# A delta-rule network on one core: the keys' stage with its convolution as diagonal matrices

## The chip, the cores and the metric

The kernel runs on one core of a Trainium2 chip, in one launch. Its time is the median device time in microseconds (us). The engines are named as in the profile: PE is TensorE, DVE is VectorE, ACT is ScalarE, POOL is GpSimd, and SP is SyncE, whose queue issues the DMA transfers.

## The reference, cut to what matters

A network of two layers on `x` of 4 batches x 512 tokens x 256. Each layer is a gated delta rule (16 key heads, 32 value heads, head size 128) and a feed-forward part (experts in layer 0, weights by a table in layer 1), both with a layer norm ahead. What bears on the change is how the keys are made:

```
mixed = x @ W_qkv
xp = pad(mixed, 3 zero tokens in front)
conv = sum(xp[:, i:i + T] * conv_w[:, i] for i in range(4))
q, k, v = split(silu(conv))
k = k * rsqrt(sum(k * k) + 1e-6)
for each token t, in order:
    S = S * exp(g[t])
    S = S + k[t] (outer) (v[t] - k[t] . S) * beta[t]
    o[t] = q[t] . S
```

## The kernel before

`build` runs, for each of the two layers, a layer norm with the gates, `key_blocks` (the keys' stage), `delta_attention` and the feed-forward part. The stages stand one after the other, with a barrier of all engines between them. The delta rule is computed in chunks of 128 tokens. Within a chunk a triangular system is solved, whose matrix holds the products of the chunk's keys with each other. `key_blocks` computes, for all heads ahead of `delta_attention`, the keys, these products, and the inverses of the 32x32 blocks on the matrices' diagonal. `delta_attention` loads all three from DRAM.

The work of `key_blocks` is cut into 64 **slots**: slot q is head h = q // 4 and chunk c = q % 4, for all four batches together, so 512 columns. Each engine's program is written out by hand, and they meet at semaphores.

- **TensorE** (L382 to 410). The convolution over 4 taps is folded into the weights: `wf` = weights x taps, for each tap. For one slot there are 2 halves of the input size x 4 taps x 3 terms = 24 matmuls of 128x512 (L404) into `pk`, which has two buffers. The three terms are high x high, high x low and low x high: each float32 operand is split into a rounded high part and the low part that is left. Behind the projection of slot q come the `products` of slot q - 1 (L388), one for each batch.
- **ScalarE** (L413 to 477). The silu of `pk` gives the keys `kT` (L463). The products are copied from PSUM (L428) and, by `copy_own`, once more by blocks: four copies of 32 partitions (L432) bring the 32x32 diagonal blocks into `own`. Between slots stand `split` (the high part of the folded weights, L418), `transpose_blocks` (L450) and `spread_gains` (the decay of each token, spread over a block, L442).
- **VectorE** (L480 to 550). `fold` (L485) and `low_part` (L490) make the weights of a head. `prepare` transposes the blocks of one head to **lanes** (L505): afterwards each of the 128 partitions holds one whole 32x32 block, as 1024 columns. It then makes norms (L508, L510), the decay of every pair by a scan (L518), multiplies (L521), negates transposed into `T` (L523) and sets the diagonal to one (L526). Then the blocks of a group of heads are solved together, in 30 pairs of steps (L546, L549). The groups are written in a table.
- **SyncE** (L331 to 379). It loads weights and taps four heads ahead, stores each slot's keys and products, and for each group its inverses `T` and their transposes.

```python
GROUPED = (2, 3, 3, 3, 2, 2, 1)
...
for k in range(KD):
    for i in range(TAPS):
        at = slice(c * P + i, (c + 1) * P + i)
        for n, (wt, xt) in enumerate(terms):
```

## Time and profile before

| what | value |
|---|---|
| three executions | 5302.17, 5293.13, 5298.67 us (median 5298.67) |
| the profiled execution | 5298.91 us, its span 5297.0 us |
| PE busy | 4837.2 us, 91% of the span |
| PEld (weight load) busy | 4035.7 us, 76% |
| DVE busy | 3898.5 us, 74% |
| ACT busy | 3021.6 us, 57% |
| POOL busy | 848.2 us, 16% |
| DMA | 397.17 MB, 75 GB/s on the mean |
| granted TensorE clock | 0.96 of full speed |

The span is the time from the first to the last instruction of the profile. The shares are means over stages with different limits, so they don't tell what one stage costs. The profile's chain of work that ended last stands at 21% for PE and 8% for ACT, with at most 5% on one line.

### The profile page before, as it was taken

How to read it: one execution, taken by the hardware profiler on the slowest of the kernel's cores; microseconds unless marked ns; L12 is line 12 of the kernel's file. 1: busy time of each engine (PE TensorE's matmuls, PEld its weight loads, DVE VectorE, ACT ScalarE, POOL GpSimd, SP SyncE). 2: the span in 40 equal slices, each digit the busy share in tenths (PEclk: the TensorE clock that was granted, in tenths of full speed). 3: DMA queues.
4: the chain of work that ended last, by engine and by line, in shares of the span. 5: the costliest groups of instructions: out<-in, count | busy, mean ns of one | idle time of the engine just before them, and what ended most of it. 6: DMA issues, size and time to landing. Idle time of an engine off the chain costs nothing. (4 is left out here: it accounts for less than half of the span.)

```text
span 5297.0 us, 92532 instructions
## 1 busy us (share of the span) xinstructions
PE 4837.2 (91%) x33236; PEld 4035.7 (76%) x33236; DVE 3898.5 (74%) x7398; ACT 3021.6 (57%) x9830; POOL 848.2 (16%) x868
## 2 busy tenths in 40 slices
PE   5999966999999999999969989399999999999998
PEld 3577745888888888888845877288888888888887
DVE  6836896777777777777742488877777777777776
ACT  1134435667767667776621444266666666666665
POOL 0000001222222222222200000022222222222222
PEclk7999988999999999999979999699999999999999
DMA  1022322222222222222200233222222222222221
GB/s 53 25 86 105 119 103 79 72 72 75 76 70 79 66 75 76 70 75 81 59 28 25 103 111 116 98 64 71 75 72 74 76 68 75 76 70 79 67 75 59
DMA packets 481681, 397.17 MB, mean 75 GB/s; under 512 B 302280, under 2 KB 377592, under 8 KB 480782
## 3 DMA queue, kind: packets, MB, share of 16 engines
q1 hardware_dynamic: 481230, 391.29, 24.4%
q8 instruction: 267, 4.37, 0.3%
q14 instruction: 184, 1.51, 0.1%
HBM read 287.79 MB, written 103.38 MB: 74 GB/s over the span
## 5 line engine op out<-in xcount | busy, mean ns | idle before, releaser
L1113 DVE SCALAR_TENSOR_TENSOR conv_l<-mix_l,taps_l,conv_l 128x512 f32<-128x512 f32 x1152 | 924.4, 803 | 357.7 <-ACT conv_l L949 330.5
L758 PE MATMUL pj_l<-x_high,w_high_l 128*128 128x512 f32 x1280 | 587.3, 459 | 160.2 <-ACT w_high_l L958 160.2
L1305 POOL TENSOR_TENSOR fac_l<-den_l,powers 128x4 f32<-128x4 f32 x256 | 257.7, 1007 | 1849.0 <-DVE den_l L1220 1846.2
L758 PE MATMUL pj_l<-x_high,w_low_l 128*128 128x512 f32 x1280 | 516.8, 404 | 0.0
L758 PE MATMUL pj_l<-x_low,w_high_l 128*128 128x512 f32 x1280 | 512.1, 400 | 0.0
L923 PE MATMUL gb_l<-wo_l,gT_l 128*128 128x256 f32 x2048 | 482.0, 384 | 0.0
L404 PE MATMUL pk_l<-x_high,wf_high_l 128*128 128x512 f32 x1024 | 425.2, 415 | 20.9 <-DVE wf_low_l L490 20.9
L1081 ACT ACTIVATE Z_l<-gb_l 128x128 f32<-128x128 f32 x1024 | 266.7, 290 | 306.7 <-PE gb_l L914 305.9
L923 PEld LDWEIGHTS gb_l<-wo_l,gT_l 128*128 128x128 f32 x2048 | 371.2, 190 | 72.9 <-ACT Z_l L1081 31.6
L1230 DVE SCALAR_TENSOR_TENSOR x<-gb_l,fac_l,x 128x256 f32<-128x256 f32 x1024 | 412.9, 476 | 10.1
L758 PEld LDWEIGHTS pj_l<-x_high,w_high_l 128*128 128x128 f32 x1280 | 241.3, 189 | 230.0 <-ACT w_high_l L958 160.5
L404 PE MATMUL pk_l<-x_high,wf_low_l 128*128 128x512 f32 x1024 | 411.9, 402 | 0.0
L404 PE MATMUL pk_l<-x_low,wf_high_l 128*128 128x512 f32 x1024 | 410.9, 401 | 0.0
L1072 ACT ACTIVATE y_l<-gb_l 128x512 f32<-128x512 f32 x256 | 152.8, 597 | 385.5 <-PE gb_l L887 382.8
L948 ACT ACTIVATE mix_l<-pj_l 128x512 f32<-128x512 f32 x384 | 238.3, 620 | 176.6 <-PE pj_l L758 171.7
L758 PEld LDWEIGHTS pj_l<-x_high,w_low_l 128*128 128x128 f32 x1280 | 241.4, 189 | 87.8 <-issue 25.3
L1152 DVE TENSOR_TENSOR_SCAN decay_l<-rows_l,diag_b_l 128x512 f32<-128x512 f32 x256 | 299.8, 1212 | 0.0
L1000 ACT ACTIVATE vn_l<-kk_l,ncol_l 128x128 f32<-128x128 f32 x1024 | 284.1, 441 | 16.7 <-PE kk_l L798 16.7
L1272 POOL TENSOR_TENSOR ncol_l<-n_l,powers 128x4 f32<-128x4 f32 x128 | 130.2, 1017 | 999.8 <-DVE n_l L1121 999.8
L949 ACT ACTIVATE conv_l<-pj_l,taps_l 128x512 f32<-128x512 f32 x384 | 274.5, 715 | 0.0
L758 PEld LDWEIGHTS pj_l<-x_low,w_high_l 128*128 128x128 f32 x1280 | 242.7, 190 | 35.9
L887 PE MATMUL gb_l<-vn_l,X_l 128*128 128x128 f32 x2048 | 256.9, 278 | 12.0 <-DVE vn_l L1198 12.0
(189 smaller groups left out, 10983.6 us busy)
## 6 DMA issues: line engine op xcount, KB each, us to landing
rows_l<-rows_dram SPq DMA_DIRECT2D x128, 1024.0 KB, 5.6
k_dram<-kT_l SPq DMA_DIRECT2D x128, 256.0 KB, 2.0
kk_dram<-key_kkS_l SPq DMA_DIRECT2D x128, 256.0 KB, 2.0
kq_l<-k_dram SPq DMA_DIRECT2D x128, 256.0 KB, 3.3
kkS_l<-kk_dram SPq DMA_DIRECT2D x128, 256.0 KB, 5.8
w_raw_l<-in_wx SPq DMA_DIRECT2D x32, 640.0 KB
t_dram<-lane_t_l SPq DMA_DIRECT2D x6, 1536.0 KB, 7.0
key_taps_l<-in_ktaps SPq DMA_DIRECT2D x32, 256.0 KB, 3.7
```

What stands on the lines that cost most here:

```text
L404: ins = nc.tensor.matmul(pk[:, q % 2, :], wt[:, h % RING, k, i, :], xt[:, k, :, at], start=(k == 0 and i == 0 and n == 0), stop=(k == KD - ...
L758: ins = nc.tensor.matmul(pj_bank(c, t), wt[:, k, t, :], xt[:, k, :, at], start=(k == 0 and n == 0), stop=(k == KD - 1 and n == 2))
L887: ins = nc.tensor.matmul(gb[:, 0, g, bank(b)], X[:, g, bank(b)], rhs[:, g, bank(b)], start=True, stop=True)
L923: ins = nc.tensor.matmul(gb[:, b // 2, g, (b % 2) * DIM:(b % 2 + 1) * DIM], gT[:, g, bank(b)], wo[:, g, :], start=True, stop=True)
L948: nc.scalar.activation(mix[:, t, :, HALO:], by4(pj_bank(c, t)), ACT.Copy)
L949: nc.scalar.activation(conv[:, t, :], pj_bank(c, t), ACT.Copy, scale=taps[:, h, t, HALO:HALO + 1]).then_inc(pj_read, 1)
L1000: ins = nc.scalar.activation(vn[:, g, bank(b)], kk[:, g, bank(b)], ACT.Copy, scale=ncol[:, b:b + 1])
L1081: ins = nc.scalar.activation(Z[:, g, bank(b)], gb[:, 0, g, bank(b)], ACT.Square, accum_out=ss_o[:, g, b:b + 1])
L1113: ins = nc.vector.scalar_tensor_tensor(out, mix[:, t, :, i:i + P], wt(i), out, ALU.mult, ALU.add)
L1152: nc.vector.tensor_tensor_scan(decay[:, g, :], rows[:, c % 2, g, 0, :], diag_b[:, g, :], 0.0, ALU.mult, ALU.add).then_inc(decay_ok, 1)
L1230: nc.vector.scalar_tensor_tensor(xt, gb[:, b // 2, g, (b % 2) * DIM:(b % 2 + 1) * DIM], fac[:, g, b:b + 1], xt, ALU.mult, ALU.add).then_in ...
L1305: nc.gpsimd.tensor_tensor(fac[:, g, :], den[:, g, :], m.powers[:, 1, :], ALU.pow).then_inc(fac_ok[g], 1)
```

## The change

Only `key_blocks` is changed, and the layout of its taps.

- **Convolution behind the projection.** The weights hold no taps now. The projection of a slot is 6 matmuls into `pk` (three buffers). ScalarE keeps its high part (`keep_high`), VectorE its low part (`keep_low`), both in SBUF with three columns ahead of each head's tokens. The convolution is 12 matmuls, 4 taps x 3 terms, whose stationary operand is a diagonal matrix of one tap for 128 channels (`convolve`, into `pc`). ScalarE makes the diagonals out of an identity, eight a head (`tap_diagonals`). TensorE's order becomes: projection of slot q, convolution of q - 2, products of q - 3.
- **Blocks to lanes by DMA.** `copy_own` and VectorE's transpose are gone. Behind each slot's products SyncE issues eight stores, each a 32x32 block of four batches, into a new DRAM buffer `own_dram` that is laid out by lanes, and behind a head's last slot one load of its 128 lanes (`load_lanes`).
- **Groups** are now one head, seven times two, and one. Norms, scan and multiplication take a whole group at once. The negation moves to ScalarE (`negate`, one a head), and VectorE waits for it (`negated`).
- **Low parts between steps.** `keep_until` puts VectorE's low parts of the next group's slots between the solve steps of this one, at fixed places.

VectorE, the preparation of a group; `lane_k` holds the blocks, `lane_t` the inverses. Before, for one head:

```order
L505 STREAM_TRANSPOSE lane_k_l<-own_l 128x1024
L508 TENSOR_SCALAR lane_n_l<-lane_k_l 128x32
L510 RECIPROCAL lane_rn_l<-lane_n_l 128x32
L514 TENSOR_TENSOR lane_diag_l<-lane_rn_l,lane_beta_l 128x32
L518 SCALAR_TENSOR_TENSOR lane_decay_l<-gains_l,lane_diag_l 128x1024
L521 TENSOR_TENSOR lane_k_l<-lane_k_l,lane_decay_l 128x1024
L523 TENSOR_SCALAR lane_t_l<-lane_k_l 128x1024
L526 MEMSET lane_t_l 128x32
```

In the change, for a group of two heads:

```order
L555 TENSOR_TENSOR p_low_l<-pk_l,p_high_l 128x4x128
L591 TENSOR_SCALAR lane_n_l<-lane_k_l 128x64
L593 RECIPROCAL lane_rn_l<-lane_n_l 128x64
L595 TENSOR_TENSOR lane_diag_l<-lane_rn_l,lane_beta_l 128x2x32
L600 SCALAR_TENSOR_TENSOR lane_decay_l<-gains_l,lane_diag_l 128x2048
L555 TENSOR_TENSOR p_low_l<-pk_l,p_high_l 128x4x128
L604 TENSOR_TENSOR lane_k_l<-lane_k_l,lane_decay_l 128x2048
L555 TENSOR_TENSOR p_low_l<-pk_l,p_high_l 128x4x128
L607 MEMSET lane_t_l 128x2x32
L615 TENSOR_TENSOR lane_step_l<-lane_k_l,lane_t_l 128x2x30
L618 TENSOR_TENSOR lane_t_l<-lane_t_l,lane_step_l 128x2x30
```

The transpose and the negation are gone, eight instructions a head have become six a group, and low parts of slots stand between scan, multiplication and the MEMSET of the diagonal.

ScalarE, behind the last head of a group. Before, the end of that slot and the next one (`lane_k` is not touched; `gains` are spread between them):

```order
L428 ACTIVATE key_kkS_l<-key_kk_l 128x512
L432 ACTIVATE own_l<-key_kk_l 32x256 x4
L442 ACTIVATE gains_l<-gain_l 128x1024 x3
L463 ACTIVATE kT_l<-pk_l 128x512
L428 ACTIVATE key_kkS_l<-key_kk_l 128x512
L432 ACTIVATE own_l<-key_kk_l 32x256 x4
```

In the change, the iterations five and six slots behind the group's last head, with what each row waits for:

```order
L469 ACTIVATE p_high_l<-pk_l 128x4x128 [waits k_mm_l0]
L477 ACTIVATE kT_l<-pc_l 128x512 [waits k_out_odd_l0,key_kk_mm_l0,key_conv_mm_l0]
L483 ACTIVATE key_kkS_l<-key_kk_l 128x512 [waits kk_out_even_l0,key_kk_mm_l0]
L497 ACTIVATE lane_t_l<-lane_k_l 128x1024 [waits tt_ok_l0,t_out_even_l0,prep_l0]
L469 ACTIVATE p_high_l<-pk_l 128x4x128 [waits k_mm_l0]
L477 ACTIVATE kT_l<-pc_l 128x512 [waits k_out_even_l0,key_kk_mm_l0,key_conv_mm_l0]
L483 ACTIVATE key_kkS_l<-key_kk_l 128x512 [waits kk_out_odd_l0,key_kk_mm_l0]
L461 ACTIVATE tap_high_l<-eye,key_taps_high_l 128x128 [waits key_conv_mm_l0]
L461 ACTIVATE tap_low_l<-eye,key_taps_low_l 128x128
L461 ACTIVATE tap_high_l<-eye,key_taps_high_l 128x128
L461 ACTIVATE tap_low_l<-eye,key_taps_low_l 128x128
L497 ACTIVATE lane_t_l<-lane_k_l 128x1024 [waits tt_ok_l0,t_out_even_l0,prep_l0]
```

The two rows on `lane_t` are the negations of the group's two heads. The second stands behind a high part, a silu, a copy of products and four diagonals.

SyncE, slot by slot. Before, with the weights of a later head:

```order
L368 DMA k_dram<-kT_l 128x512
L351 DMA kk_dram<-key_kkS_l 128x512
L335 DMA wk_l<-in_wk 128x256
L336 DMA key_taps_l<-in_ktaps 128x512
L368 DMA k_dram<-kT_l 128x512
```

In the change, the last slots of a head:

```order
L386 DMA k_dram<-kT_l 128x512 [waits k_silu_l0]
L353 DMA kk_dram<-key_kkS_l 128x512 [waits key_kk_copied_l0]
L359 DMA own_dram<-key_kkS_l 32x4x32 x8
L386 DMA k_dram<-kT_l 128x512 [waits k_silu_l0]
L353 DMA kk_dram<-key_kkS_l 128x512 [waits key_kk_copied_l0]
L359 DMA own_dram<-key_kkS_l 32x4x32 x8
L386 DMA k_dram<-kT_l 128x512 [waits k_silu_l0]
L353 DMA kk_dram<-key_kkS_l 128x512 [waits key_kk_copied_l0]
L359 DMA own_dram<-key_kkS_l 32x4x32 x8
L367 DMA lane_k_l<-own_dram 128x1024 [waits kk_out_odd_l0,kk_out_even_l0]
L386 DMA k_dram<-kT_l 128x512 [waits k_silu_l0]
```

Eight stores stand behind each store of products now, and the load of the lanes stands behind those of the head's last slot.

The diff, cut to its core:

```diff
-    PREP = 7
-    SCANNED = 4
+    PREP = 5
     SLOTS = KHEADS * CHUNKS
-    RING = 4
-    WAITING = 5
-    GROUPED = (2, 3, 3, 3, 2, 2, 1)
+    RING = 3
+    LANED = 6
+    GROUPED = (1,) + (2,) * 7 + (1,)
     MOST = max(GROUPED)
+    STORES = 1 + QUADS * GROUPS
...
-        taps = sb("key_taps", [P, RING, TAPS, P])
+        taps = sb("key_taps", [P, KHEADS, TAPS])
+        taps_high = sb("key_taps_high", [P, KHEADS, TAPS], F32R)
+        taps_low = sb("key_taps_low", [P, KHEADS, TAPS])
         wk = sb("wk", [P, RING, KD, P])
-        wf = sb("wf", [P, 2, KD, TAPS, P])
-        wf_high = sb("wf_high", [P, RING, KD, TAPS, P], F32R)
-        wf_low = sb("wf_low", [P, RING, KD, TAPS, P], F32R)
+        wk_high = sb("wk_high", [P, 2, KD, P], F32R)
+        wk_low = sb("wk_low", [P, 2, KD, P], F32R)
+        tap_high = sb("tap_high", [P, 2, TAPS, P], F32R)
+        tap_low = sb("tap_low", [P, 2, TAPS, P], F32R)
+        p_high = sb("p_high", [P, 2, BATCH, HALO + SEQ], F32R)
+        p_low = sb("p_low", [P, 2, BATCH, HALO + SEQ], F32R)
...
-        pk = ps("pk", [P, 2, WIDE])
+        pk = ps("pk", [P, 3, WIDE])
+        pc = ps("pc", [P, 2, WIDE])
...
+        ring_of = lambda h: (h + 1) % LANED
...
                     sp.dma_start(m.kk_dram[L][h, c], kkS[:, q % 2, :]).then_inc(kk_out[q % 2], 16)
+                    for r in range(QUADS):
+                        rows = slice(r * QUAD, (r + 1) * QUAD)
+                        own = by4(kkS[rows, q % 2, :])[:, :, rows]
+                        for g in range(GROUPS):
+                            lane = r * QUAD + (c * GROUPS + g) * BATCH
+                            sp.dma_start(m.own_dram[L][h, lane:lane + BATCH].rearrange("b i j -> i b j"),
+                                         own).then_inc(kk_out[q % 2], 16)
+
+                def load_lanes(h):
+                    for par in range(2):
+                        sp.wait_ge(kk_out[par], 16 * STORES * (h + 1) * CHUNKS // 2)
+                    if h >= LANED:
+                        sp.wait_ge(solve, STEPS * (group_of[h - LANED] + 1))
+                    sp.dma_start(K[:, ring_of(h), :, :], m.own_dram[L][h]).then_inc(lane_in[ring_of(h)], 16)
...
-                for q in range(SLOTS):
+                for q in range(SLOTS + 1):
                     h, c = divmod(q, CHUNKS)
                     if c == 2 and h + RING < KHEADS:
                         load_weights(h + RING)
                     if c == 2 and h - 1 in last_of[1:]:
                         store_blocks(last_of.index(h - 1) - 1)
-                    sp.wait_ge(k_silu, q + 1)
-                    sp.dma_start(m.k_dram[L][h, c], kT[:, q % 2, :]).then_inc(k_out[q % 2], 16)
+                    if q < SLOTS:
+                        sp.wait_ge(k_silu, q + 1)
+                        sp.dma_start(m.k_dram[L][h, c], kT[:, q % 2, :]).then_inc(k_out[q % 2], 16)
                     if q >= 1:
                         store_products(q - 1)
-                store_products(SLOTS - 1)
+                    if q >= 1 and c == 0:
+                        load_lanes(h - 1)
...
+                def project(q):
+                    h, c = divmod(q, CHUNKS)
+                    if c == 0:
+                        pe.wait_ge(wk_high_ok, h + 1)
+                        pe.wait_ge(wk_low_ok, h + 1)
+                    if q >= 3:
+                        pe.wait_ge(low_ok, q - 2)
+                    at = slice(HALO + c * P, HALO + (c + 1) * P)
+                    terms = ((wk_high, m.x_high), (wk_high, m.x_low), (wk_low, m.x_high))
+                    for k in range(KD):
+                        for n, (wt, xt) in enumerate(terms):
+                            ins = nc.tensor.matmul(pk[:, q % 3, :], wt[:, h % 2, k, :], xt[:, k, :, at],
+                                                   start=(k == 0 and n == 0), stop=(k == KD - 1 and n == 2))
+                    ins.then_inc(k_mm, 1)
+
+                def convolve(q):
+                    h, c = divmod(q, CHUNKS)
+                    pe.wait_ge(low_ok, q + 1)
+                    if c == 0:
+                        pe.wait_ge(diag_ok, 2 * TAPS * (h + 1))
+                    if q >= 2:
+                        pe.wait_ge(k_silu, q - 1)
+                    terms = ((tap_high, p_high), (tap_low, p_high), (tap_high, p_low))
+                    for i in range(TAPS):
+                        for n, (wt, pt) in enumerate(terms):
+                            ins = nc.tensor.matmul(pc[:, q % 2, :], wt[:, h % 2, i, :],
+                                                   pt[:, h % 2, :, c * P + i:(c + 1) * P + i],
+                                                   start=(i == 0 and n == 0), stop=(i == TAPS - 1 and n == 2))
+                    ins.then_inc(c_mm, 1)
...
+                        pe.wait_ge(kk_cp, q - 1)
...
-                            at = slice(c * P + i, (c + 1) * P + i)
-                            for n, (wt, xt) in enumerate(terms):
...
+                for q in range(SLOTS + 3):
+                    if q < SLOTS:
+                        project(q)
+                    if 2 <= q < SLOTS + 2:
+                        convolve(q - 2)
+                    if q >= 3:
+                        products(q - 3)
...
+                def tap_diagonals(h, some):
+                    if h >= 2:
+                        act.wait_ge(c_mm, CHUNKS * (h - 1))
+                    for i in some:
+                        for src, dst in ((taps_high[:, :, :].bitcast(F32), tap_high), (taps_low[:, :, :], tap_low)):
+                            nc.scalar.activation(dst[:, h % 2, i, :], eye, ACT.Copy,
+                                                 scale=src[:, h, i:i + 1]).then_inc(diag_ok, 1)
...
+                def keep_high(q):
...
+                    nc.scalar.activation(p_high[:, h % 2, :, HALO + c * P:HALO + (c + 1) * P], by4(pk[:, q % 3, :]),
+                                         ACT.Copy).then_inc(high_ok, 1)
...
-                    by_b = kk[:, q % 2, :].rearrange("p (b n) -> p b n", b=BATCH)
-                    for r in range(QUADS):
-                        rows = slice(r * QUAD, (r + 1) * QUAD)
-                        nc.scalar.activation(own[rows, h % WAITING, c, :, :, :], bcast(by_b[rows, :, rows], 1, GROUPS),
-                                             ACT.Copy).then_inc(own_cp, 1)
...
+                def negate(k, n):
+                    act.wait_ge(prep, PREP * (k + 1))
+                    if k >= 2:
+                        act.wait_ge(t_out[k % 2], 16 * (k // 2))
+                        act.wait_ge(tt_ok, k - 1)
+                    nc.scalar.activation(T[:, k % 2, n, :, :], K[:, ring_of(first_of[k] + n), :, :].rearrange(
+                        "p j i -> p i j"), ACT.Copy, scale=-1.0).then_inc(negated, 1)
...
+                for q in range(SLOTS + 3):
                     h, c = divmod(q, CHUNKS)
-                    act.wait_ge(k_mm, q + 1)
-                    if q >= 2:
-                        act.wait_ge(kk_mm, q - 1)
-                        act.wait_ge(k_out[q % 2], 16 * (q // 2))
-                    nc.scalar.activation(kT[:, q % 2, :], pk[:, q % 2, :], ACT.Silu).then_inc(k_silu, 1)
-                    if q >= 1:
-                        copy_own(q - 1)
-                    if h - 1 in last_of:
-                        k = last_of.index(h - 1)
-                        if c == 1:
-                            for n in folded_at(k):
-                                split(n)
-                        if c == 2 and k >= 1:
+                    if q < SLOTS:
+                        keep_high(q)
+                    if 2 <= q < SLOTS + 2:
+                        silu(q - 2)
+                    if q >= 3:
+                        copy_products(q - 3)
+                    if c == 0 and 1 <= h < KHEADS - 1:
+                        weights_high(h + 1)
+                    if c >= 2 and 1 <= h < KHEADS - 1:
+                        tap_diagonals(h + 1, range(2 * c - 4, 2 * c - 2))
+                    for k in range(len(GROUPED) - 1):
+                        start = CHUNKS * (last_of[k] + 1)
+                        if q == start + 3 and k >= 1:
                             transpose_blocks(k - 1)
-                        if c == 3 and k + 1 < len(GROUPED):
-                            spread_gains(k + 1)
-                copy_own(SLOTS - 1)
+                        if q == start + 4 and k + 2 < len(GROUPED):
+                            spread_gains(k + 2)
+                        for n in range(GROUPED[k]):
+                            if q == start + 5 + n:
+                                negate(k, n)
...
-                    nc.vector.transpose(flat(K[:, n, :, :]), own[:, h % WAITING, :, :, :, :].rearrange(
-                        "p c g b j -> p j (c g b)")).then_inc(laned, 1)
...
+                def keep_low(q):
+                    h, c = divmod(q, CHUNKS)
+                    dve.wait_ge(high_ok, q + 1)
+                    at = slice(HALO + c * P, HALO + (c + 1) * P)
+                    nc.vector.tensor_tensor(p_low[:, h % 2, :, at], by4(pk[:, q % 3, :]),
+                                            p_high[:, h % 2, :, at].bitcast(F32), ALU.subtract).then_inc(low_ok, 1)
+                    if c == 1 and 1 <= h < KHEADS - 1:
+                        weights_low(h + 1)
+
+                kept = 0
+
+                def keep_until(n):
+                    nonlocal kept
+                    while kept < min(n, SLOTS):
+                        keep_low(kept)
+                        kept += 1
...
+                for k, size in enumerate(GROUPED):
+                    before = CHUNKS * (last_of[k] + 1) + 3
+                    after = before + CHUNKS * GROUPED[min(k + 1, len(GROUPED) - 1)]
+                    keep_until(before)
+                    for n in range(size):
+                        h = first_of[k] + n
+                        dve.wait_ge(lane_in[ring_of(h)], 16 * (h // LANED + 1))
...
-                    nc.vector.tensor_scalar(t, K[:, n, :, :].rearrange("p j i -> p i j"), -1.0, None,
-                                            ALU.mult).then_inc(prep, 1)
...
+                    keep_until(before + 1)
+                    dve.wait_ge(prep, PREP * k + 4)
+                    nc.vector.tensor_tensor(Kk, Kk, decay[:, 0:size, :, :], ALU.mult).then_inc(prep, 1)
+                    keep_until(before + 2)
+                    dve.wait_ge(negated, last_of[k] + 1)
+                    nc.vector.memset(diagonal(t), 1.0).then_inc(unit, 1)
...
+                        keep_until(before + 2 + (after - before - 2) * j // (QUAD - 2))
```

## Rows read from the trace of the kernel before

**Rows 1.** Table of stretches: us, then busy us (instructions) by engine, clock, DMA
```profile
283.00:822.00 539.00, 430.88 (x2048) 352.67 (x2048) 390.39 (x584) 228.69 (x433) 0.00 (x0) 0.90 0.29 103
2884.00:3424.00 540.00, 430.99 (x2048) 352.78 (x2048) 391.56 (x586) 227.50 (x432) 0.00 (x0) 0.90 0.29 103
756.00:822.00 66.00, 0.00 (x0) 0.00 (x0) 55.63 (x123) 5.80 (x3) 0.00 (x0) 0.50 0.12 42
```

**Rows 2.** Order of time, ScalarE, then TensorE: start, us, engine, line, operation, [idle before]
```profile
312.16 0.60 ACT L463 ACTIVATE kT_l<-pk_l 128x512 f32<-128x512 f32 x1 [3.63 <-PE pk_l L404]
...
318.73 0.60 ACT L463 ACTIVATE kT_l<-pk_l 128x512 f32<-128x512 f32 x1 [3.63 <-PE pk_l L404]
...
313.33 0.40 PE L404 MATMUL pk_l<-x_high,wf_low_l 128*128 128x512 f32 x1
313.57 0.40 PE L404 MATMUL pk_l<-x_high,wf_high_l 128*128 128x512 f32 x1
```

**Rows 3.** Order of time, VectorE, preparation of three-head groups
```profile
445.93 2.07 DVE L505 STREAM_TRANSPOSE lane_k_l<-own_l 128x1024 f32<-128x1024 f32 x1
...
448.90 2.29 DVE L518 TENSOR_TENSOR_SCAN lane_decay_l<-gains_l,lane_diag_l 128x1024 f32<-128x1024 f32 x1
...
533.55 2.06 DVE L505 STREAM_TRANSPOSE lane_k_l<-own_l 128x1024 f32<-128x1024 f32 x1
```

**Rows 4.** Order of time, ScalarE and TensorE, one wait and what follows
```profile
466.59 2.95 ACT L442 ACTIVATE gains_l<-gain_l 128x1024 f32<-128x1024 f32 x3 [12.64 <-DVE lane_decay_l L518]
...
470.22 2.08 PE L388 MATMUL key_kk_l<-kT_l 128*128 128x128 f32 x8 [6.92 <-ACT kT_l L463]
...
472.52 0.63 PE L404 MATMUL pk_l<-x_low,wf_high_l 128*128 128x512 f32 x1
```

**Rows 5.** Order of time, first issue of the stage, then VectorE's last two groups
```profile
283.89 0.37 SPq L335 DMA_DIRECT2D wk_l<-in_wk  x1
...
753.93 0.22 DVE L546 TENSOR_TENSOR lane_step_l<-lane_k_l,lane_t_l 128x60 f32<-128x60 f32 x1
...
776.86 0.60 DVE L546 TENSOR_TENSOR lane_step_l<-lane_k_l,lane_t_l 128x420 f32<-128x420 f32 x1
...
785.97 0.22 DVE L549 TENSOR_TENSOR lane_t_l<-lane_t_l,lane_step_l 128x60 f32<-128x60 f32 x1
...
793.82 0.19 DVE L546 TENSOR_TENSOR lane_step_l<-lane_k_l,lane_t_l 128x30 f32<-128x30 f32 x1
...
815.53 0.19 DVE L549 TENSOR_TENSOR lane_t_l<-lane_t_l,lane_step_l 128x30 f32<-128x30 f32 x1
```

**Rows 6.** Groups of instructions, VectorE, 283 to 822 us: busy us, mean ns, idle before
```profile
L521 DVE TENSOR_TENSOR lane_k_l<-lane_k_l,lane_decay_l 128x1024 f32<-128x1024 f32 x16 | 19.6, 1225 | 0.5
L490 DVE TENSOR_TENSOR wf_low_l<-wf_l,wf_high_l 128x1024 fp32r<-128x1024 f32 x16 | 19.4, 1222 | 22.3 <-ACT wf_high_l L418 22.3
```

**Rows 7.** Groups of instructions, VectorE, whole span
```profile
L1168 DVE TENSOR_TENSOR ap_l<-kk_l,decay_l 128x512 f32<-128x512 f32 x256 | 163.0, 674 | 0.0
```

**Rows 8.** ScalarE: order of time, two rows; groups of instructions, whole span
```profile
296.84 1.99 ACT L442 ACTIVATE gains_l<-gain_l 128x1024 f32<-128x1024 f32 x2
...
970.69 2.45 ACT L1012 ACTIVATE ke_l<-ktok_l,decay_l 128x128 f32<-128x128 f32 x8
...
L450 ACT ACTIVATE lane_tt_l<-lane_t_l 128x1024 f32<-128x1024 f32 x32 | 64.7, 2080 | 114.3 <-DVE lane_t_l L549 114.1
```

**Rows 9.** DMA issues: out<-in, count, KB each, median us from issue to landing
```profile
kk_dram<-key_kkS_l SPq DMA_DIRECT2D x128, 256.0 KB, 2.0
...
Te_l<-t_dram SPq DMA_DIRECT2D x256, 32.0 KB, 1.8
...
t_dram<-lane_t_l SPq DMA_DIRECT2D x2, 512.0 KB, 2.6
```

**Rows 10.** SyncE's queue: order of time, one issue; one line's issues, ns min/median/max
```profile
950.32 0.45 SPq L700 DMA_DIRECT2D Xd_l<-tt_dram  x1
...
L128 SPq DMA_DIRECT2D lane_dram<-beta_rows_l x8: 589/590/591, 69.7 to 2745.4; - x8
```

More of the change, by code:

```diff
@@ L452, in transpose_blocks @@
                     ins.then_inc(tt_ok, 1)
-                for h in range(RING):
-                    split(h)
+                act.wait_ge(taps_in, 16)
+                nc.scalar.activation(taps_high[:, :, :], taps[:, :, :], ACT.Copy).then_inc(taps_ok, 1)
+                weights_high(0)
+                act.wait_ge(taps_ok, 2)
+                tap_diagonals(0, range(TAPS))
+                weights_high(1)
+                tap_diagonals(1, range(TAPS))
+                act.wait_ge(lanes_in, 16 * 2 * QUADS)
@@ L1616, in build @@
                      for L in range(2)]
+        m.own_dram = [nc.dram_tensor(f"own_dram{L}", (KHEADS, P, QUAD, QUAD), F32, kind="Internal").ap()
+                      for L in range(2)]
         m.t_dram = [nc.dram_tensor(f"t_dram{L}", (KHEADS, P, QUAD, QUAD), F32, kind="Internal").ap()
```

182 lines of the change are left out of this document (73 added, 109 removed).

## The prediction, made before the changed kernel ran

> **What bounds the kernel now.** I looked first at the page's chain of work: it is spread over all stages and no line carries more than a few per cent of it, so the limit has to be read stage by stage. Next the table by stretches [rows 1]: Keys' stage stands twice, 283 to 822 us and 2884 to 3424 us, equally long and equally busy, and only these two are touched. In the first row VectorE is busy for 390 of 539 us and TensorE for 431; in the last row TensorE has nothing for 66 us while VectorE works. So two engines share the limit: TensorE until its last product, then VectorE.
>
> The order of time says how they couple. ScalarE's silus, at 312.16 and 318.73, are 6.57 us apart and each waited 3.6 us for TensorE [rows 2]: that is a slot of 24 projection matmuls, whose starts are 0.236 us apart, and the products, which therefore take 6.57 - 5.66 = 0.91 us. VectorE begins to prepare the three-head groups at 445.93 and 533.55 [rows 3], 87.6 us for three heads, **29.2 us a head**. And TensorE once waits 6.92 us for ScalarE, which had itself waited 12.64 us for VectorE's scan [rows 4]; after that the first matmuls take 0.63 us instead of 0.40, the lower clock (1.2 GHz). The stage runs from the first weight load at 283.89 to the last solve step's end at 815.72 [rows 5]: **531.8 us**.
>
> **The change, part by part.** All is worked out for layer 0 and doubled.
>
> *TensorE.* A slot has 6 + 12 = 18 matmuls of 128x512 instead of 24: 18 x 0.236 + 0.91 = 5.16 us, 1.41 less, or 90 us in 64 slots. Little of it reaches the end: the new slot needs a low part from VectorE before its taps, and VectorE makes them at fixed places between its own steps.
>
> *VectorE.* Gone are, for each head, a low part and an as large fold (1.22 each [rows 6]), the 32x32 transpose (2.07 [rows 3]) and the negation, which is of the size of the multiplication beside it (1.2 [rows 6]): 5.7 x 16 = 91 us. Added are 64 low parts from PSUM; the nearest row, 128x512 from PSUM, takes 0.67 us [rows 7], of which I count 0.62 between starts: 40 us; and 16 weight low parts, a quarter as wide as the old ones, estimated at 0.42: 7 us. Nine groups instead of seven: a two-head solve takes 786.19 - 753.93 = 32.3 us and a one-head solve 815.72 - 793.82 = 21.9 [rows 5], so a group costs 11.5 us beside its heads, two groups 23. Net: 91 - 47 - 23 = 21 us less work.
>
> *ScalarE.* The four 32x256 copies of a slot go; a high part of the silu's size (0.60 [rows 2]), eight 128x128 diagonals a head (0.31 us each, 8 in 2.45 [rows 8]) and the negation as a transposed copy (2.08, as the transposed copies of T [rows 8]) come. It has room, but what counts is where in its order the negations stand.
>
> *The new waits.* (a) VectorE keeps low parts s+3 and s+4 (s is the slot behind the group's last head) and then waits for `negated`. ScalarE's second negation stands at its iteration s+6, behind the high part of s+6, silu, the copy of the products of s+3 and four diagonals. From the start of the preparation: norms 1.15 (0.9 for one head, the scan 2.29 [rows 3]), scan of two heads 4.4, low part 0.65 (6.2); convolution 12 x 0.236 + 0.1 = 2.9, products 0.91, projection 1.42, convolution 2.83, products 0.91 (15.2); hand-over and copy 0.9, diagonals 1.2, negation 2.1 (**19.4 us**). VectorE by itself would be ready at 1.15 + 4.4 + 0.62 + 2.35 (multiplication of two heads [rows 6]) + 0.62 = 9.2, so it idles 10.2 us in each of seven groups. (b) VectorE waits for the lanes to land. The last head's products need low part s, which is kept before step 21 of the solve; behind it VectorE has ten step pairs (9.3 us, 776.86 to 786.19 [rows 5]), two low parts and a weight part, 11.0. The path: convolution 2.83, products 0.91, copy 0.9, nine store issues, landing 2.0, one 512 KB transfer 2.6 [rows 9]. The issues: behind another one an issue takes 0.45 us [rows 10] and some hundredths pass between two; I take 0.36 + 8 x 0.47 = 4.1. Sum 13.4, so the wait is about 2.5 us.
>
> *A group of two then takes* 9.2 + 10.2 + 0.2 (unit diagonal) + 32.3 + 6 x 0.62 + 2 x 0.42 + 2.5 = **59.0 us**, 29.5 a head: no better than the 29.2 of now. What is left are the edges.
>
> - Start: four loads instead of eight ahead of the lane loads, about 1.9 us less; ScalarE lays out gains from 296.84 on [rows 8], 12.95 after the start, now 11.0; three heads of gains 3.0, table load 1.3, high and low part 1.3: 16.6. Then 4 projections, 5 convolutions and 4 products (5.7 + 14.2 + 3.6) make 40.1, and the lane path 0.9 + 4.1 + 2.0 + 2.6 makes **49.7 us**.
> - First group to second: 8 slots x 5.16 = 41.3, and about 2 of TensorE's wait for a low part: **93 us**.
> - Six periods of 59.0: **447 us**.
> - The last pair without later low parts: 8.6 + 10 + 0.2 + 32.3 = 51: **498 us**.
> - The last head: 4.5 + 2.1 + 0.1 + 21.9 = 28.6: **526.7 us**.
>
> Against 531.8 that is 5.1 us less a stage, 10.2 in all. The profiled execution took 5298.9 us (span 5297.0, 1.9 around it), 0.2 from the median of 5298.67; 5298.9 - 10.2 = 5288.7, and I say **5288**. A measurement of this kernel tells 0.2%, 10.6 us, from no change, so the forecast lies on that line.
>
> *Costs that no row shows.* The own-block stores write 1024 pieces of 128 bytes a slot; no row has small writes. Loads of such pieces (`Te_l`, 256 of them, 32 KB) land in 1.8 us [rows 9]; so I take the stores at 2.0. Lower end: every issue 0.36 from start to start takes 8 x 0.11 = 0.9 off wait (b) in seven groups and off the start, 8 us a stage (5272); low parts and diagonals 0.05 cheaper each give 0.6 a group, 4 a stage (5264); landing and lane load together 1 us shorter, 7 a stage (5250). Upper end: the rival below.
> The Trainium skill ("DMA: Bandwidth & Descriptors", Specifications) says that below 512 bytes the DMA engine does a read-modify-write, which speaks against these stores; it gives no price for one. By the row the sum stays at 5288; where the rule bites, it becomes that of the second rival.
>
> *The clock.* TensorE idles about 3 us and then 7 us in each group. The wait of 6.92 us was followed by some slower matmuls: the products took 2.08 us, some 1.1 over their usual time, and the first projection matmul 0.63, 0.23 more than usual [rows 4]; three such make it 1.8 us in all. Behind the long wait TensorE has slack (VectorE gives a low part every 6.1 us against 5.16), so I charge nothing; were it 1 us a group, 14 in all, and up to 25 if the short waits did it too, since those lie in chain (a).
>
> **The rivals.**
> 1. *Forecast*, 5275 to 5300: the two waits eat what the shorter slots give. For it: both waits follow from the order of the rows on ScalarE and SyncE, whatever the exact prices. Chance 0.52.
> 2. *The stores bind (slower)*. Place: SyncE's nine issues behind each slot's products, and the lane load that waits for them. A store whose shape is changed on the way (`lane_dram`) takes 0.59 to issue even alone [rows 10]; at 0.63 from start to start SyncE needs 0.36 + 0.36 + 8 x 0.63 = 5.8 us a slot against TensorE's 5.16: 12 slots x 0.64 = 8 us before the second group, and 8 x 0.16 = 1.3 us a group on (b), 9: 17 a stage, **5322**. Dear pieces do the same: there are 64 an engine in a slot. It decides once SyncE or the DMA engines need 5.16 us a slot, that is 0.55 us from store to store or 81 ns a piece. For it: a `Te_l` load, 16 pieces an engine, lands in 1.8 us [rows 9], which only says under 112 ns a piece. Against it: the 0.45 us of the small loads. The lower clock in chain (a) would come to 5310. Chance 0.26.
> 3. *Cheap stores and no clock loss*: 5250 to 5270. Chance 0.15.
> 4. *The negations are in time*. If wait (a) is not there, 10.2 x 7 x 2 = 143 us go: about **5145**. Against it stands the program's order: the second negation cannot be earlier than TensorE's second convolution. Chance 0.05. The rest, 0.02, for what I have missed.
>
> **How the numbers follow.** The forecast is that of case 1. Of its 0.52 about 0.27 lies below 5288.3 (faster by over 0.2%), 0.24 within and 0.01 above; with cases 3 and 4 faster is 0.47. Of case 2, 0.02 lies within and 0.24 above; what I have missed (0.02) I count as slower. That makes 0.26 for same and 0.27 for slower. The range runs from case 3 to the dearer end of case 2, 5245 to 5340; case 1 alone has 5275 to 5300.
>
> **What would show it.** Right: the low-part rows stand in the solve every 5 or so steps; VectorE idles about 10 us ahead of the MEMSET on `lane_t`, released by ScalarE, in seven groups, and 2 to 3 us ahead of the norms, released by the lane load; preparations stand 59 us apart; the first begins 50 us after the first load; a free slot is 5.2 us; TensorE's end moves little. Wrong: an idle of under 5 us ahead of that MEMSET (case 4), issue times of the own-block stores over 0.55 us or lane loads that wait over 5 us (case 2), low parts well over 0.7 us, or a stage outside 518 to 550 us.

## The result: 0.57% more time, where 0.2% less had been forecast

The changed kernel takes 5326.0 us (median; 5323.35 to 5331.34), the kernel before 5295.9 beside it. The ratio is 1.0057, with a 95% interval of 1.004 to 1.0074. So it is **slower**, by 30 us, where I had said 5288 and put 0.27 on that side. The time lies within my range, near the second rival's 5322, but that rival has to be judged by its mechanism and not by its number.

The profiled execution took 5323.89 us, its span is 5322.1. The page's busy times went down or stayed all the same: PE 4719.7 us (4837.2 before), DVE 3835.8 (3898.5), ACT 3022.0 (3021.6). Less work and more time means waiting. The table of stretches answers to [rows 1]; the columns are the same:

```profile
283.00:831.00 548.00, 373.23 (x1664) 298.54 (x1664) 358.10 (x681) 229.38 (x386) 0.00 (x0) 0.84 0.43 124
2898.00:3443.00 545.00, 369.46 (x1664) 295.20 (x1664) 358.63 (x682) 226.76 (x385) 0.00 (x0) 0.85 0.42 123
756.00:831.00 75.00, 7.18 (x28) 5.89 (x28) 56.64 (x128) 13.02 (x9) 0.00 (x0) 0.55 0.21 67
```

In the first row VectorE is busy for 358 of 548 us and TensorE for 373, where they had 390 of 539 and 431: neither limits the stage by its work now. The stage runs from the issue of the first weight load at 282.59 to the last solve step's end at 827.99, 545.4 us against 531.8, and in layer 1 543.3 against 531.6. These 13.6 and 11.7 us account for the 25.1 us by which the span grew.

Where VectorE stands still is told by two lines of the program, over both layers: the MEMSET on the unit diagonal, and the first norm of a group. The indented rows say what ended the idle time ahead of the line, how many us it was in all, and how many times.

```profile
L607 DVE MEMSET lane_t_l<- x18: 85/112/112, 342.7 to 3420.2; 128x64 f32 x14, 128x32 f32 x4
...
  ACT lane_t_l L497: 181.2, 18
...
L591 DVE TENSOR_SCALAR lane_n_l<-lane_k_l x18: 180/218/225, 330.7 to 3413.7; 128x64 f32<-128x64 f32 x14, 128x32 f32<-128x32 f32 x4
...
  DMA lane_k_l<-own_dram: 101.7, 16
```

That is **181.2 us** behind ScalarE's negations and **101.7 us** behind the lane loads, 283 us in all. Of the 101.7 us, 26.2 lie ahead of the first preparation of each layer and 20.8 ahead of the second. The twelve later waits are 3.7 to 5.6 us each. One group of two in order of time, VectorE:

```profile
495.95 0.68 DVE L555 TENSOR_TENSOR p_low_l<-pk_l,p_high_l 128x512 fp32r<-128x512 f32 x1
502.03 0.22 DVE L591 TENSOR_SCALAR lane_n_l<-lane_k_l 128x64 f32<-128x64 f32 x1 [5.40 <-DMA lane_k_l<-own_dram]
...
503.18 4.42 DVE L600 TENSOR_TENSOR_SCAN lane_decay_l<-gains_l,lane_diag_l 128x2048 f32<-128x2048 f32 x1
507.52 0.67 DVE L555 TENSOR_TENSOR p_low_l<-pk_l,p_high_l 128x512 fp32r<-128x512 f32 x1
508.10 2.28 DVE L604 TENSOR_TENSOR lane_k_l<-lane_k_l,lane_decay_l 128x2048 f32<-128x2048 f32 x1
510.30 0.68 DVE L555 TENSOR_TENSOR p_low_l<-pk_l,p_high_l 128x512 fp32r<-128x512 f32 x1
522.76 0.11 DVE L607 MEMSET lane_t_l<- 128x64 f32 x1 [11.78 <-ACT lane_t_l L497]
```

From 510.98 to 522.76 it waits for this, on ScalarE:

```profile
513.00 0.60 ACT L477 ACTIVATE kT_l<-pc_l 128x512 f32<-128x512 f32 x1
513.89 0.60 ACT L483 ACTIVATE key_kkS_l<-key_kk_l 128x512 f32<-128x512 f32 x1 [0.29 <-PE key_kk_l L436]
514.39 2.09 ACT L497 ACTIVATE lane_t_l<-lane_k_l 128x1024 f32<-128x1024 f32 x1
516.35 0.60 ACT L469 ACTIVATE p_high_l<-pk_l 128x512 fp32r<-128x512 f32 x1
518.16 0.60 ACT L477 ACTIVATE kT_l<-pc_l 128x512 f32<-128x512 f32 x1 [1.20 <-PE pc_l L426]
519.05 0.60 ACT L483 ACTIVATE key_kkS_l<-key_kk_l 128x512 f32<-128x512 f32 x1 [0.29 <-PE key_kk_l L436]
519.54 0.39 ACT L461 ACTIVATE tap_high_l<-eye,key_taps_high_l 128x128 fp32r<-128x128 f32 x1
...
520.71 1.92 ACT L497 ACTIVATE lane_t_l<-lane_k_l 128x1024 f32<-128x1024 f32 x1
```

The first negation starts at 514.39. The second stands behind the silu, the copy and the four diagonals of the next slot, and these behind TensorE, whose convolution began late and at the lower of its two clocks:

```profile
508.24 0.80 PE L426 MATMUL pc_l<-p_high_l,tap_high_l 128*128 128x512 f32 x1 [5.46 <-DVE p_low_l L555]
508.83 0.63 PE L426 MATMUL pc_l<-p_high_l,tap_low_l 128*128 128x512 f32 x1
...
512.10 0.40 PE L426 MATMUL pc_l<-p_high_l,tap_high_l 128*128 128x512 f32 x1
```

After 5.46 us without work, the matmuls start 0.43 us apart instead of 0.236, until 511.8. The table by stretches has the granted clock in its last column but two: 0.50 (1.2 GHz) in the first stretch, 1.00 (2.4 GHz) in the next.

```profile
508.20:511.80 3.60, 3.56 (x8) 2.84 (x9) 2.78 (x2) 1.39 (x2) 0.00 (x0) 0.50 0.95 308
512.10:518.00 5.90, 5.90 (x31) 4.87 (x30) 0.00 (x0) 4.46 (x6) 0.00 (x0) 1.00 0.47 124
```

The path to the lanes, on SyncE:

```profile
490.67 0.34 SPq L353 DMA_DIRECT2D kk_dram<-key_kkS_l  x1
491.05 3.79 SPq L359 DMA_DIRECT2D own_dram<-key_kkS_l  x8
497.58 0.34 SPq L367 DMA_DIRECT2D lane_k_l<-own_dram  x1
```

Eight own-block stores, 0.47 us each from start to start, then 2.7 us until the last has landed (1.2 us in most other groups), then the load, whose data VectorE gets at 502.03, 4.45 us after the issue. The DMA table, which answers to [rows 9]:

```profile
rows_l<-rows_dram SPq DMA_DIRECT2D x128, 1024.0 KB, 5.6
...
kq_l<-k_dram SPq DMA_DIRECT2D x128, 256.0 KB, 3.3
...
own_dram<-key_kkS_l SPq DMA_DIRECT2D x1024, 16.0 KB, 1.6
lane_k_l<-own_dram SPq DMA_DIRECT2D x32, 512.0 KB, 4.1
```

### The profile page after: what moved, and what is told of

Same layout as the page of the kernel before. It is cut to its first block and busy times, and to the rows that moved or that the text cites. A ratio compares the mean times of both kernels' runs of the same rounds, so it can differ in the third digit from the quotient of the medians.

```text
span 5322.1 us, 92334 instructions
## 1 busy us (share of the span) xinstructions
PE 4719.7 (89%) x32468; PEld 3927.1 (74%) x32468; DVE 3835.8 (72%) x7596; ACT 3022.0 (57%) x9736; POOL 848.2 (16%) x868
## 5 line engine op out<-in xcount | busy, mean ns | idle before, releaser
L426 PE MATMUL pc_l<-p_high_l,tap_high_l 128*128 128x512 f32 x512 | 236.5, 462 | 206.9 <-DVE p_low_l L555 206.7
L426 PEld LDWEIGHTS pc_l<-p_high_l,tap_high_l 128*128 128x128 f32 x512 | 110.2, 215 | 261.5 <-DVE p_low_l L555 235.7
L477 ACT ACTIVATE kT_l<-pc_l 128x512 f32<-128x512 f32 x128 | 76.3, 596 | 368.3 <-PE pc_l L426 368.1
L1047 ACT ACTIVATE diag_b_l<-kk_l 128x128 f32<-128x128 f32 x1024 | 267.7, 281 | 0.0
```

The source lines that it names most:

```text
L426: ins = nc.tensor.matmul(pc[:, q % 2, :], wt[:, h % 2, i, :], pt[:, h % 2, :, c * P + i:(c + 1) * P + i], start=(i == 0 and n == 0), stop= ...
L1047: ins = nc.scalar.activation(sq_kq[:, bank(n)], kk[:, w, bank(b)], ACT.Square, accum_out=ss_kq[:, n:n + 1])
```

## The experiments

The theory, A: a group of two is VectorE's work plus two waits, both set by the order of rows, one on ScalarE (for the negations) and one on TensorE, ScalarE and SyncE together (for the lanes). The rival, B: the stores bind (my second rival), or TensorE's chain does, and the waits only show it. All ratios below are against the kernel before, measured beside each version. Its median lay between 5289.6 and 5298.5 us there, so a difference in us between two versions that were not measured side by side can be off by some 9 us. The ratios and the waits within one trace are the safer numbers.

**The negation back on VectorE.**

```diff
-                            if q == start + 5 + n:
-                                negate(k, n)
...
-                    dve.wait_ge(negated, last_of[k] + 1)
...
+                    nc.vector.tensor_scalar(t, Kk.rearrange("p h j i -> p h i j"), -1.0, None,
+                                            ALU.mult).then_inc(negated, 1)
+                    dve.wait_ge(negated, k + 1)
```

> Only the negation goes back to VectorE, a whole group at once, behind its low part; the wait for ScalarE's negations is gone. Theory A (two waits by order: 181 us of VectorE's idle time are waits for the negations, and nothing else holds the group): a group of two falls from 62 us by the wait of 12 and rises by a negation of 2.4, so to about 52.5, the waits for the lane loads stay near 5 us, and the time is 5190 us (5175 to 5215). Theory B (the own-block stores or TensorE's chain set the pace, and the wait for the negations only hides it): the wait ahead of the norms grows from 5 us to 12 or more, and the time stays between 5290 and 5326.

Measured: 5192.11 us, ratio 0.9798 (0.9782 to 0.9815), as expected. Of the two waits, only the one ahead of the norms is left:

```profile
  DMA lane_k_l<-own_dram: 111.7, 16
```

It grew by 10 us in both layers together (101.7 in the changed kernel), not by the 181.2 that went. So B falls for the wait for the negations: what took its place is the negation itself (2.3 us for a group of two, some 37 us), and 134 us came off the time.

**The negations one iteration earlier on ScalarE.**

```diff
+                        if q == start + 4:
+                            for n in range(GROUPED[k]):
+                                negate(k, n)
                         if q == start + 4 and k + 2 < len(GROUPED):
...
-                            if q == start + 5 + n:
-                                negate(k, n)
```

> The negations stay on ScalarE, but both stand one iteration earlier in its order, right behind the copy of the products, ahead of the gains. Theory A: they start when VectorE's multiplication ends, so VectorE waits some 3.5 to 4 us for them instead of 12; 8 us x 7 groups x 2 layers less, 5215 us (5200 to 5235). Theory B: the time moves to the wait for the lane loads, 5290 to 5326. If it is not the place in the order but the transposed copy itself that is slow, the wait stays over 8 us.

Measured: 5220.91 us, ratio 0.985 (0.9834 to 0.9867), as expected.

```profile
  ACT lane_t_l L497: 57.6, 18
...
  DMA lane_k_l<-own_dram: 123.1, 16
```

The instructions are the same as in the changed kernel, and only their place differs. 124 us of the wait go, 21 come back at the lanes, and the time falls by 105 us. So that much was lost by the place alone. What is left, 3.5 to 4.1 us in each group of two, is about the time of the two negations (2.1 and 1.9 us), beside which VectorE has one low part to do.

**TensorE kept at work in its idle times.** The extra matmuls write a bank that nobody reads.

```diff
+                    for k in range(len(GROUPED) - 1):
+                        for at, more in ((5, 16), (7, 22)):
+                            if k >= 1 and q == CHUNKS * (last_of[k] + 1) + at and q < SLOTS:
+                                for _ in range(more):
+                                    nc.tensor.matmul(spare[:, :], m.x_high[:, 0, 0, HALO:HALO + P],
+                                                     m.x_high[:, 0, :, HALO:HALO + P], start=True, stop=True)
```

> TensorE does 16 and 22 matmuls of 128x512 into a bank that nobody reads, in its two idle times of each group (the fifth and the seventh slot behind the group's last head), so that it does not stand still for 5.5 and 6.8 us. If the lower clock after the idle time is what makes the wait for the negations 1.8 us longer than I had forecast, the convolution behind it is back at 0.236 us from start to start, the wait falls from 12 to 10.2 us and the time by 7 x 1.8 x 2 = 25 us to 5300. If the lower clock costs nothing on the path (TensorE's slack takes it), the time stays at 5326.

Measured: 5307.15 us, ratio 1.0014 (1.0005 to 1.0024), 19 less than the changed kernel, where I had expected 25.

```profile
507.88 0.50 PE L427 MATMUL pc_l<-p_high_l,tap_high_l 128*128 128x512 f32 x1 [0.16 <-DVE p_low_l L562]
508.22 0.40 PE L427 MATMUL pc_l<-p_high_l,tap_low_l 128*128 128x512 f32 x1
508.45 0.40 PE L427 MATMUL pc_l<-p_low_l,tap_high_l 128*128 128x512 f32 x1
...
  ACT lane_t_l L504: 161.7, 18
```

The same convolution now starts its matmuls 0.236 us apart from the second on, and the wait is 10.3 us in the middle groups, 161.7 in all. More work on TensorE made the kernel faster: the clock's loss was on the path. The waits for the lanes did not fall, 103.9 us in all.

**One low part ahead of the lanes' wait.**

```diff
-                    keep_until(before)
+                    keep_until(before + 1)
```

> One low part of each group (slot s + 3) stands ahead of VectorE's wait for the lanes instead of behind the scan; nothing else moves. Theory A with TensorE's chain in the wait for the negations: the convolution of s + 3 starts 6 us earlier, the chain to the second negation then hangs on slot s + 4 alone; the wait falls by 2 to 3 us and the slots behind come earlier, 5285 us (5270 to 5305). Theory B: no change, 5320 to 5330.

Measured: 5274.81 us, ratio 0.9955 (0.9938 to 0.9971), 51 less than the changed kernel and within what I had expected. The wait for the negations is 141.8 us in all, 40 less. That for the lanes reads 83.9 us, 17.8 less, but 11.7 of these are only counted elsewhere: at the first preparation of each layer VectorE now waits for ScalarE's high part first (4.69 us in layer 0), and then for the lanes.

**The products one place earlier**, on TensorE, ScalarE and SyncE.

```diff
+                    if q >= 3:
+                        products(q - 3)
                     if 2 <= q < SLOTS + 2:
                         convolve(q - 2)
-                    if q >= 3:
-                        products(q - 3)
...
```

> The changed kernel with the products of slot q - 3 one place earlier on three engines: ahead of the convolution of q - 2 on TensorE, their copy ahead of the silu of q - 2 on ScalarE, their stores and the lane load ahead of the store of the keys on SyncE. The lanes then hang on low part s - 1 instead of s. Theory A: the wait ahead of the norms (4 to 5 us in the later groups) is gone, and the wait for the negations falls by some 2 us since its chain has one product less; 5240 us (5225 to 5265). Rival (the wait ahead of the norms is the throughput of SyncE's issues or of the DMA engines, which have ten transfers a slot to do, not the place of the products): it stays at 4 us or more, and the time is over 5290.

Measured: 5237.02 us, ratio 0.99 (0.9884 to 0.9917), as expected.

```profile
  DMA lane_k_l<-own_dram: 39.5, 4
```

The 4 waits that are left are those ahead of the first two groups in each layer; behind them the lanes are always there in time. Nothing was taken from SyncE or the DMA engines. So this wait, too, was one of order at that length of the slots. The wait for the negations fell as well, from 181.2 to 155.5 us.

**Both waits taken away.** The edits of the first and the fifth experiment together.

> Both waits taken away: the negation on VectorE (as in e1_neg_vector) and the products one place earlier (as in e5_products_first). Theory A: a group of two is VectorE's own work, 11.5 + 36 = 47 to 48 us, 5 less than in e1_neg_vector; 5140 us (5125 to 5160). Rival: the later slots cannot be faster than SyncE's issues, some 5 us a slot or 40 us a group, plus the stalls of its queue behind each landing; then the wait ahead of the norms stays, and the time is 5165 or more.

Measured: 5159.14 us, ratio 0.9748 (0.9732 to 0.9765). I had said 5140 (5125 to 5160): the rest of the wait for the lanes is 81.8 us, 48.9 of it ahead of the first two preparations of each layer and 1.3 to 3.8 in each of the later groups. The faster groups have come near to what SyncE can issue, which goes on here without a pause between slots:

```profile
362.12 0.43 SPq L390 DMA_DIRECT2D k_dram<-kT_l  x1
362.60 0.43 SPq L353 DMA_DIRECT2D kk_dram<-key_kkS_l  x1
363.07 3.82 SPq L359 DMA_DIRECT2D own_dram<-key_kkS_l  x8
366.94 0.43 SPq L390 DMA_DIRECT2D k_dram<-kT_l  x1
```

From one store of keys to the next are 4.82 us, and a group of two needs eight such slots and two stalls for landings. Between 426 and 530 us SyncE's pauses of over 0.3 us make 5.5 us in all, against 22 in the changed kernel.

**The same with the low part ahead of the lanes.** The edits of the fourth and the sixth.

> e6_vector_products_first with low part s + 3 ahead of the wait for the lanes. If VectorE alone is the limit by now, the order of its own work changes little but the start and the last groups: 5130 us (5115 to 5145). If the slots (TensorE behind VectorE's low parts) were still late, it gives more than 15 us.

Measured: 5148.54 us, ratio 0.9737 (0.972 to 0.9754). That is 10.6 us less than without it, but a miss: I had expected 5115 to 5145. The first preparation starts 2.5 us earlier in layer 0 (328.36 for 330.81) and 0.4 in layer 1, and the lanes are still waited for, 60.9 us in all. So VectorE alone was not yet the limit.

**Four of the eight stores on ScalarE's queue**, first on the kernel of the first experiment.

```diff
-                        for g in range(GROUPS):
+                        for g in range(1):
...
+                    for r in range(QUADS):
+                        nc.scalar.dma_start(m.own_dram[L][h, lane:lane + BATCH].rearrange("b i j -> i b j"),
+                                            by4(kkS[rows, q % 2, :])[:, :, rows]).then_inc(kk_out[q % 2], 16)
```

> e1_neg_vector with four of the eight own-block stores of a slot issued by ScalarE's queue instead of SyncE's; bytes and pieces are the same. If the issues on SyncE (8 x 0.47 us) are what makes the lanes late, they land 1.9 us earlier in each group and at the start, and the slots ahead of the second group are no longer as long as SyncE's 5.0 us: the wait ahead of the norms falls from 5 to 3 us, 5160 us (5145 to 5175). If it is the pieces on the DMA engines and the landing, the wait stays at 4.5 us or more and the time at 5185 to 5195. If ScalarE's issues cost as much time there as on SyncE, 1.9 us a slot, ScalarE still has room, but the silus behind them come later: up to 5200.

Measured: 5154.74 us, ratio 0.9742 (0.9725 to 0.9758), as expected. That is 37 us less than without it, or 30 by the ratios (0.9742 for 0.9798), as the two were not measured side by side. Bytes and pieces are the same, and the wait for the lanes fell from 111.7 to 78.3 us: SyncE's issues count here. What the pieces cost is left by this as it was.

**All of it together.**

> e7_all_three with four of the eight own-block stores of a slot on ScalarE's queue. In e7_all_three VectorE still waits 1.3 to 3.4 us ahead of the norms, with SyncE issuing without a pause. If that rest is SyncE's issues, the wait goes, the first preparation starts 3 us earlier and the second group 3 to 5 us: 22 us a layer, 5105 us (5090 to 5125). If it is the landing of the pieces and the 4.3 us of the lane load, it stays over 2 us, and the time is over 5130.

Measured: **5115.32 us**, ratio 0.966 (0.9644 to 0.9676). It is the fastest version here, 3.4% faster than the kernel before, and within what I had expected.

```profile
  DMA lane_k_l<-own_dram: 20.9, 12
...
378.00:655.00 277.00, 249.38 (x1198) 203.81 (x1196) 260.33 (x456) 135.53 (x258) 0.00 (x0) 0.95 0.59 171
```

VectorE is busy for 260 of 277 us in the middle of the stage, and the stage takes 443 us (281.88 to 725.24). It is VectorE's work that limits it now, with TensorE (249 us) close behind.

**Four stores on ScalarE's queue alone**, in the changed kernel.

> The changed kernel with nothing but four of the eight own-block stores of a slot on ScalarE's queue: how much of its time is due to SyncE's issues. The start and the slots ahead of the second group gain as in e8_half_on_scalar, some 3.7 and 2 us. In each group the wait for the lanes falls by 1.9 us, and the wait for the negations, which now stand behind two times four issues on ScalarE, grows by as much if an issue costs ScalarE its 0.46 us. Theory A: 5326 less 2 x 6 = 5314 (5300 to 5320). If the stores on SyncE bind (my second rival), the whole of the loss against the kernel before goes, and the time is 5295 or less.

Measured: 5340.99 us, ratio 1.0088 (1.0072 to 1.0105). A miss: slower by 15 instead of faster by 12. (The profiled execution took 5350.52 us, 9.5 over this median.)

```profile
510.33 3.05 ACTq L489 DMA_DIRECT2D own_dram<-key_kkS_l  x4
513.49 0.42 ACT L454 ACTIVATE wk_high_l<-wk_l 128x256 fp32r<-128x256 f32 x1 [3.18 <-issue]
...
517.28 2.07 ACTq L489 DMA_DIRECT2D own_dram<-key_kkS_l  x4
519.48 2.06 ACT L504 ACTIVATE lane_t_l<-lane_k_l 128x1024 f32<-128x1024 f32 x1 [2.23 <-issue]
...
  ACT lane_t_l L504: 235.9, 18
...
  DMA lane_k_l<-own_dram: 70.4, 16
```

The lanes' wait fell by 31 us, as expected, to 70.4. But ScalarE stands still while its queue issues, mostly 1.9 to 3.3 us for four stores (3.18, 2.23 and 2.16 us in this group), and three such pauses lie ahead of the second negation. The wait behind it grew by 55 us. I had counted 1.9 us a group there. The same edit saves 30 to 37 us where VectorE doesn't wait for ScalarE's negations, and costs 15 where it does.

## Why the prediction was wrong

Point by point, for layer 0:

| step | forecast | measured |
|---|---|---|
| first norms after the first load | 49.7 us | 48.2 |
| from there to the second group | 43.3 | 47.6 |
| VectorE's wait for the negations, a group | 10.2 | 11.5 to 12.9 (9.0 in the last) |
| VectorE's wait for the lanes, a group | 2.5 | 3.7 to 5.4 |
| period of a group of two | 59.0 | 61.9 (six, from 378.36 to 749.75) |
| the stage | 526.7 | 545.4 |

**Right** were the mechanism and its two places. The forecast said that the shorter slots would be eaten by a wait for `negated` behind the low parts and one for the lanes ahead of the norms, and both are there in every group of two, the former released by ScalarE and the latter by the lane load. The experiments show that the order of the rows makes them. With the negations moved on ScalarE, their wait falls from 181.2 to 57.6 us, and with the products moved, the later waits for the lanes are gone. The own work of a group was priced a little too high (the solve with its low parts takes 35.9 us, 460.7 to 496.6, where I had 36.9).

**Wrong were the sizes of two terms**, both on the same side, and with a forecast that was 5 us a layer from no change this turned the sign.

*The clock.* The row was there [rows 4], and I had even priced it, 10 to 25 us, "since those lie in chain (a)". But I chose: "so I charge nothing". I took the idle time ahead of the convolution of s + 3 to be 3 us; it is 5.46 in the group shown (3.75 to 7.12 in layer 0), and 1.7 us are lost in that convolution. With TensorE kept at work the wait was 10.31 us, against the forecast's 10.2. The step that failed is the charge of nothing; on the wait for the negations it measures 19 us in both layers. The reason that I had given, TensorE's slack behind the long wait, holds only behind the long wait. The lower clock is on the path to the lanes as well. In four of the twelve later groups the convolution ahead of the lanes' last products runs mostly at the lower clock, and the copy of these products comes 1.5 us later (6.2 us behind the low part instead of 4.7). Two such convolutions, the first at the lower and the second at the higher clock:

```profile
548.20:552.50 4.30, 4.27 (x12) 3.39 (x13) 4.06 (x8) 0.00 (x0) 0.00 (x0) 0.64 0.15 22
486.00:489.00 3.00, 2.97 (x13) 2.41 (x14) 2.83 (x6) 0.00 (x0) 0.00 (x0) 1.00 0.19 27
```

TensorE had stood idle for 1.81 us ahead of each of the two. The extra matmuls of the third experiment stand elsewhere and did not take this loss away.

*The lane load.* I had "landing 2.0, one 512 KB transfer 2.6". VectorE has the lanes 4.2 to 4.5 us after the load's issue in every later group, 1.7 us more than the 2.6. The 2.6 came from the row `t_dram<-lane_t_l`, which is a store, from SBUF to DRAM [rows 9]; the lane load goes the other way. The profile before had loads, and those of 256 KB and more are all dearer than that: 256 KB took 3.3 us (`kq_l<-k_dram`), 3.7 (`key_taps_l<-in_ktaps`) and 5.8 (`kkS_l<-kk_dram`), and 1024 KB 5.6 (`rows_l<-rows_dram`). They spread widely, but none supports 2.6 for 512 KB. The landing of the last store took 1.2 us in most groups, less than my 2.0, but 2.7 in two of layer 0, the group shown among them. The other terms of that path were right where the clock was high (4.7 us to the copy's end, 4.17 for the nine issues).

Over layer 0 the seven waits for the negations are 10.5 us over the forecast, the six for the lanes 13.7, and the slots ahead of the second group 4.3; 1.5 are saved at the start, and the rest, 8.3, in VectorE's own work, mostly the solves with their low parts: 18.7 us, 545.4 for 526.7. Of the 13.7, some 10 are the lane load's own time and some 3 the lower clock in two groups.

**The second rival** had nearly the right number, for a reason that holds only in part. Its sign, waits for the lanes of over 5 us, did appear, in four of the six later groups of layer 0. But they come from the load, the clock and the landing, as told above, and not from dear issues: an own-block store takes 0.47 us from start to start, not 0.63, and SyncE needs 4.8 us a slot, under the 5.16 of TensorE. While the slots are 7.7 us long, as in the groups of the changed kernel, SyncE has room. Ahead of the second group the slots are short, and there it comes near: with half of the stores on ScalarE's queue that stretch took 44.1 us (327.35 to 371.44) instead of the 46.1 of the same kernel without it (331.04 to 377.17). So SyncE has a share in the 4.3 us of the table's second line, some 2 us by this, which I had not put into the forecast. Once the two waits are gone, SyncE is the next limit, as the sixth and the ninth experiment show. The pieces of 128 bytes were not dear. The share of the DMA engines in the stage rose from 0.29 of 539 us to 0.43 of 548, 79 us on 16 engines, for 65,536 pieces and 16 lane loads. My estimate from this is at most some 20 ns a piece, where 81 would have bound. (The tap loads that went are 4 MB, fewer than the 8 MB of the lane loads that came, so they don't hide a dearer piece.) The read-modify-write of which the Trainium skill speaks ("DMA: Bandwidth & Descriptors", Specifications) is neither shown nor excluded by that; its price, if there is one, is in these 20 ns.

The fourth rival, that the negations are in time, could not come true in this order. The fourteen waits that it would have spared measured 166 us (181.2 less 15.6 in the one-head groups), where I had 143.

What stays open: how far the 4.2 to 4.5 us of the lane load could fall, as no run changed its shape; why the last store's landing took 2.7 us in two groups; why the clock fell in some of the convolutions on the lanes' path and not in others; and what groups of three would give with the waits gone.

## What to carry to other kernels

When work is moved to an engine that has room, look at the row behind which it will stand there, and what that row waits for: 4 us of negation cost 12 us of waiting because the second of the two stood two iterations late. Price a transfer by rows of the same direction, and an idle time of TensorE on the path by what the first matmuls behind it take. A wait that an order makes can be taken away, wholly or for the most part, by a swap of rows without taking away work; here one move back, two swaps and a split queue turned 0.6% slower into 3.4% faster.

## What the hardware showed that I had not expected

- Adding 38 matmuls a group to TensorE's idle times saved 19 us, since those behind ran 0.236 us apart instead of 0.43.
- Four DMA issues on ScalarE's queue held up ScalarE itself for 1.9 to 3.3 us in most places. Four issues took 1.86 us at the median there, as on SyncE (1.9), but on ScalarE they hold up copies and negations, and that cost VectorE time where it waited for them.
- Issues can get dearer. On SyncE, behind the stores of T, the store of the products took 1.32 us to issue and eight own-block stores 6.80, instead of 0.43 and 3.8. The DMA engines were busy for 0.95 of the time in a stretch of this (508.20 to 511.80, shown above). That their load is the cause is not shown; no run here changed it alone.

```profile
504.16 0.43 SPq L344 DMA_DIRECT2D t_dram<-lane_t_l  x1
...
506.14 1.32 SPq L353 DMA_DIRECT2D kk_dram<-key_kkS_l  x1
507.50 6.80 SPq L359 DMA_DIRECT2D own_dram<-key_kkS_l  x8
```
